# First lists built from raw x with one float-coded table, a bias table filled row by row, up weights kept in SBUF, and joined score tasks

**Trace summary.** One profiled execution on the slowest core, in us unless ns is written; L12 is line 12 of the kernel. 1 busy time (PEld: TensorE's weight loads), 2 busy tenths in 40 slices (PEclk: granted clock), 3 DMA queues, 4 the chain that ended last, 5 costly groups with the idle time before them and its releaser, 6 DMA issues.

```text
span 1146.5 us, 25281 instructions
## 1 busy us (share of the span) xinstructions
PE 949.4 (83%) x7694; PEld 773.5 (67%) x7694; DVE 751.3 (66%) x2650; ACT 605.4 (53%) x1630; POOL 623.1 (54%) x578
## 2 busy tenths in 40 slices
PE   1524999947999999989999899998998881999970
PEld 1513999946667676766776667776676661999970
DVE  4682222227999978898778897769769865333327
ACT  1201333325877778767788677777577561333320
POOL 2153444536777686557655378545385452455543
PEclk9996999988999999999999999999899995999995
DMA  7897788741577476100000000000000001777746
GB/s 206 128 99 252 205 210 209 204 94 31 106 125 123 82 134 117 17 10 30 1 2 2 1 20 20 2 2 1 3 32 6 1 20 57 206 206 212 206 141 194
DMA packets 105951, 106.57 MB, mean 93 GB/s; under 512 B 10034, under 2 KB 77748, under 8 KB 105824
## 3 DMA queue, kind: packets, MB, share of 16 engines
q1 hardware_dynamic: 96720, 86.41, 31.7%
q0 software_dynamic: 9104, 18.57, 7.2%
HBM read 65.22 MB, written 40.24 MB: 92 GB/s over the span
## 4 chain that ended last, share of the span: by engine, by line
PE 62%; DVE 20%; issue 6%; DMA 4%; ACT 3%; POOL 2%; another core or an unknown queue 1%; DVEq 1%; SPq 0%; POOLq 0%; ACTq 0%
PE bank L1366 11%; PE bank L1376 11%; PE bank L1438 10%; PE bank L1447 9%; PE bank L1463 9%; PE bank L1470 4%; DVE prob L1256 2%; DVE x_sb L1216 2%; PE bank L1299 2%; PE bank L1358 1%; PE bank L1301 1%; PE bank L1300 1%; DVE x_sb L1134 1%; DVE pT L1269 1%; ACT prob L877 1%
## 5 line engine op out<-in xcount | busy, mean ns | idle before, releaser
L791 POOL TENSOR_TENSOR prob<-prob,rsum 128x256 f32<-128x256 f32 (+3 forms) x256 | 315.2, 1257 | 197.4 <-DVE rsum L1263 196.7
L877 ACT ACTIVATE prob<-prob,negmax 128x384 f32<-128x384 f32 (+3 forms) x512 | 282.1, 553 | 95.6 <-DVE negmax L1256 93.4
L1256 DVE CUSTOM_DVE_ANT_0 prob<-bank,bias_tab 128x384 f32<-128x384 f32 (+3 forms) x512 | 230.7, 484 | 55.0 <-PE bank L1438 52.4
L836 ACT ACTIVATE hT<-bank 128x512 f32<-128x512 f32 x144 | 86.0, 597 | 254.4 <-PE bank L1366 254.4
L1438 PE MATMUL bank<-kst,qst 64*128 64x256 f32 (+2 forms) x1536 | 178.8, 350 | 29.8 <-DVE negmax L1256 15.0
L1447 PE MATMUL bank<-ident,prob 128*128 128x128 f32 x1280 | 187.9, 281 | 2.1 <-ACT pT L884 1.9
L1438 PEld LDWEIGHTS bank<-kst,qst 64*128 64x128 f32 x1536 | 116.7, 187 | 86.4 <-issue 47.3
L1123 DVE COPY yo<-bank 128x128 f32<-128x128 f32 x144 | 42.0, 292 | 194.4 <-PE bank L1376 175.6
L1447 PEld LDWEIGHTS bank<-ident,prob 128*128 128x128 f32 x1280 | 146.0, 143 | 34.1 <-issue 17.3
L1463 PE MATMUL bank<-pT,vst 128*64 128x256 f32 x1280 | 164.9, 391 | 0.8 <-ACT pT L884 0.7
L1366 PE MATMUL bank<-xrT,w1t 128*128 128x128 f32 x1152 | 155.9, 279 | 2.3 <-DMA w1t<-L_ffn_fc_w 2.2
(11 more groups left out here) (217 smaller groups left out, 1161.9 us busy)
## 6 DMA issues: line engine op xcount, KB each, us to landing
w1t<-L_ffn_fc_w SPq DMA_DIRECT2D x144, 256.0 KB
slot_dram<-fill SPq DMA_DIRECT2D x15, 975.0 KB
bias_dram<-hg SPq DMA_DIRECT2D x1, 5120.0 KB, 54.7
xr<-slot_dram SPq DMA_DIRECT2D x72, 65.0 KB
y_dram<-yo SPq DMA_DIRECT2D x72, 64.0 KB
bias_tab<-bias_dram SPq DMA_DIRECT2D x1, 4096.0 KB, 13.3
in_tile<-y_dram SPq DMA_DIRECT2D x8, 512.0 KB, 4.8
slot_dram<-fill SPq DMA_DIRECT2D x2, 1040.0 KB
```

What stands on the lines that cost most here:

```text
L791: g.tensor_tensor(out=pv, in0=pv, in1=rsum[:, n % 8, hs].unsqueeze(2).to_broadcast([P, 2, (n % QT + 1) * P]), op=ALU.mult).then_inc(norm_d ...
L836: a.activation(hT[:, n % 2, :], bank[2 + n % 2][:], ACT.Gelu).then_inc(gelu_done, 1)
L877: a.activation(prob[n % 8][:, h, :], prob[n % 8][:, h, :], ACT.Exp, scale=-1.0, bias=negmax[:, i % 8:i % 8 + 1], accum_out=lsum[:, n % 8, ...
L1256: v.tensor_tensor_reduce(out=prob[n % 8][:, h, :], in0=BANK_OF["S", b, n, h // 2][h % 2][:, 0:w], in1=bias_tab[:, HG * (n // QT) + h, SEQ ...
```

**Starting point.**

| what | value |
|---|---|
| time, median of 3 (lowest, highest) | 1147.75 us (1146.98, 1149.38) |
| the profiled execution: its time, its span | 1148.36 us, 1146.5 us |
| TensorE matmul busy | 949.4 us (83%) |
| VectorE busy | 751.3 us (66%) |
| GpSimd busy | 623.1 us (54%) |
| ScalarE busy | 605.4 us (53%) |
| chain that ended last, by engine | TensorE 62%, VectorE 20%, issue 6%, DMA 4%, ScalarE 3%, GpSimd 2% |
| mean DMA rate over the span | 93 GB/s |
| first up matmul of the first half, of the second half | at 104.0 us, at 971.9 us |

**Computes.**

```python
E, K = 8, 2; HEADS, DIM_HEADS = 16, 64            # fc_w [8,128,512], proj_w [8,512,128]
def ffn(x):                                        # x: [4096, 128]
    gates = softmax(x @ gate_w)
    top_v, top_i = top_k(gates, 2);  top_v /= sum(top_v)
    h = gelu(einsum('nd,edf->enf', x, fc_w))
    eo = einsum('enf,efd->end', h, proj_w)
    return sum over the 2 chosen experts of eo * top_v
def attn(x):                                       # one K/V head shared by 16 query heads
    q = (x @ Wq) * DIM_HEADS**-0.5;  k, v = split(x @ Wkv)
    sim = q @ k.T + rel_emb[bucket(i - j)] * DIM_HEADS**0.5    # causal, 512 x 512
    return (softmax(sim) @ v) @ Wout + bout
x = x + 0.5 * ffn(layernorm(x))
x = x + attn(layernorm(x))
x = x + 0.5 * ffn(layernorm(x))
```

**Patch.**

- The transposes for the logits read x itself, not normalised x. The gate weights have their column means taken off (a matmul with a matrix of 1/128), and the difference of the two best logits is multiplied by the reciprocal deviation later. ScalarE makes the normalised x for the gather.
- The two best experts are searched in two parts, tiles 0 to 23 and 24 to 31.
- One table in place of two holds the pair number, coded in the upper 16 bits of a float. GpSimd's product is gone; VectorE values the first half of the pairs, ScalarE the second.
- The bias table is written from the rows in SBUF, one DMA per partition, during the first feed-forward half; the DRAM copy is gone, and the row is made after the lists.
- All up weights are loaded into SBUF at the start, and again after attention; VectorE copies the tile's expert from there.
- In attention, for query tiles 0 and 1 the two score tasks of a unit are one task that uses two banks, not twice two.
- The weight DMAs that GpSimd issues wait for the last quarter of x.

```diff
+            brow_buf = fb("brow_buf", [H, SEQ + P])
+            gate_c = fb("gate_c", [P, E])
+            shift = fb("shift", [P, TILES])
+            w1_sb = fb("w1_sb", [P, E, F])
+            w1t = fb("w1t", [P, 2, F])
+            early = bias_tab[:].rearrange("p h s -> p (h s)")
+            xn = early[:, 0:TILES * D].rearrange("p (t d) -> p t d", d=D)
...
+        def products(t):
+            return [(0, 1)] if t < 2 else [(0,), (1,)]
+        def product_of(t, c):
+            return 0 if t < 2 else c
...
+                    for pairs in products(t):
+                        task(("S", b, n, pairs[0]), {"pe": (0.68, 0.68, 0.5, 0.66)[t]},
+                             [("KL", b), ("T", *earlier(b, n, 8), t)] + [("QL", b, g, c) for c in pairs], "front", None, 2)
                     for h in range(HG):
-                        task(("TTR", b, n, h), {"dve": (0.28, 0.41, 0.55, 0.68)[t]}, [("S", b, n, h // 2), ("EXP", *earlier(b, n, 2), h)],
-                             None, (("S", b, n, h // 2), h % 2))
+                        s_task = ("S", b, n, product_of(t, h // 2))
+                        others = [("TTR", b, n, h - 2)] if len(products(t)) == 1 and h >= 2 else []
+                        task(("TTR", b, n, h), {"dve": (0.28, 0.41, 0.55, 0.68)[t]}, [s_task, ("EXP", *earlier(b, n, 2), h)] + others,
+                             None, (s_task, h % 2) if others or len(products(t)) == 2 else None)
...
+            sp.dma_start(w1_sb[:], fc_w.rearrange("e d f -> d e f")).then_inc(w1_in, 16)
...
+            def bias_sp(p):
+                if p == 0:
+                    sp.wait_ge(brow_done, 1)
+                    sp.wait_ge(xn_out, 64)
+                    sp.wait_ge(split_lo, 4)
+                sp.dma_start(bias_tab[p:p + 1, :, :], brow[:, P - 1 - p:P - 1 - p + SEQ]).then_inc(bias_in, 16)
...
+                if r:
+                    sp.wait_ge(proj_done, BATCH * NU)
+                    sp.dma_start(w1_sb[:], fc_w.rearrange("e d f -> d e f")).then_inc(w1_in, 16)
                 sp.wait_ge(route_done, r + 1)
                 if r:
                     for z in range(2):
                         sp.wait_ge(slot_out[z], 16 * PAIRS // 2)
                 for n in range(ETILES):
-                    sp.reg_load(expert_row, etile[0:1, n:n + 1])
-                    e = sp.snap(expert_row, min_val=0, max_val=E - 1)
-                    if n >= 4:
-                        sp.wait_ge(up_ps, r * ETILES + n - 3)
                     if r:
+                        if n >= 4:
+                            sp.wait_ge(xrT_ps, ETILES + n - 3)
                         sp.reg_load(slot_row, rowi[0:1, n:n + 1])
                         row = sp.snap(slot_row, min_val=0, max_val=E * ROWS)
                         if n >= 4:
                             sp.wait_ge(sidx_done, n - 3)
                         sp.dma_start(xr[:, n % 4, :], slot_dram[ds(row, P), :]).then_inc(xr_in[n % 4], 16)
-                    sp.dma_start(w1t[:, n % 4, :], fc_w[ds(e, 1), :, :].rearrange("a d f -> d (a f)")).then_inc(w1_tile[n % 4], 16)
                     if r == 0 and n >= 7:
                         y1_out_sp(n - 7)
+                    if r == 0 and 0 <= n - 4 < P // 2:
+                        for p in (2 * (n - 4), 2 * (n - 4) + 1):
+                            bias_sp(p)
...
+            g.iota(pair_bits[:], pattern=[[P, PAIRS]], base=EXPONENT * P, channel_multiplier=1).then_inc(const_done, 1)
...
+            gp.wait_ge(x_in[3], 16)
...
-                for c in range(TOPK):
-                    own = slice(c * TILES, (c + 1) * TILES)
-                    gp.wait_ge(tiles_done, c + 1)
-                    g.tensor_tensor(out=which[:, own, 1, :], in0=which[:, own, 0, :],
-                                    in1=tile_val[:, own].unsqueeze(2).to_broadcast([P, TILES, ETILES]),
-                                    op=ALU.mult).then_inc(pool_onehot, 1)
+                gp.wait_ge(split_lo, 4)
...
+                everything = slice(0, TILES)
                 act.wait_ge(const_done, 13)
-                ln_act(0, slice(0, TILES))
-                with act.Fori(0, TILES // 8) as i:
-                    for u in range(2):
-                        act.wait_ge(xnT_ps, i * 2 + (u + 1))
-                        a.activation(xngT[:, u, :], bank[u][:], ACT.Copy).then_inc(xnT_sb, 1)
+                a.activation(shift[:, 0:1], eps_t[:], ACT.Copy)
+                for i in range(TILES // 4):
+                    act.wait_ge(xnT_ps, i + 1)
+                    a.activation(xngT[:, i % 2, :], bank[i % 2][:], ACT.Copy).then_inc(xnT_sb, 1)
+                    if i == 4:
+                        ln_log(0, everything)
+                    if i == 5:
+                        ln_exp(0, everything)
+                act.wait_ge(rstd_done, 1)
+                for t in range(TILES):
+                    a.activation(xn[:, t, :], x_sb[:, t, :], ACT.Identity, scale=rstd[:, t:t + 1], bias=shift[:, t:t + 1]).then_inc(xn_done, 1)
...
+                act.wait_ge(tiles_done, 2)
+                for j in range(TILES, PAIRS):
+                    a.activation(which[:, j, 1, :], which[:, j, 0, :], ACT.Copy, scale=pair_val[:, j:j + 1]).then_inc(valued_done, 1)
...
+                inverse_deviation(ln_ln, 0, slice(0, TILES))
+                v.scalar_tensor_tensor(out=shift[:], in0=mean[:], scalar=-1.0, in1=rstd[:], op0=ALU.mult, op1=ALU.mult).then_inc(rstd_done, 1)
+                for t0, t1, logits in ((0, FIRST_PART, bank[2]), (FIRST_PART, TILES, bank[6])):
+                    part, nt = slice(t0, t1), t1 - t0
+                    bc = lambda t: t.unsqueeze(2).to_broadcast([P, nt, E])
+                    dve.wait_ge(logit_ps, t1)
+                    lg = logits[:, 0:nt * E].rearrange("p (t e) -> p t e", e=E)
+                    rev = rev8[:].unsqueeze(1).to_broadcast([P, nt, E])
+                    src = lg
+                    for c in range(TOPK):
...
+                    v.tensor_tensor(ohb[:, part, :], oh[:, 0, part, :], oh[:, 1, part, :], ALU.add).then_inc(hot_done, 1)
+                step_done(v.tensor_tensor(wtmp[:, 0, :], top[:, 1, :], top[:, 0, :], ALU.subtract))
+                v.tensor_tensor(wtmp[:, 0, :], wtmp[:, 0, :], rstd[:], ALU.mult).then_inc(lg_diff, 1)
...
-                dve.wait_ge(xn_out, 64)
-                async_done(v.tensor_tensor(tilef[:], pos[:], posf[:, 0, :], ALU.subtract))
-                dve.wait_ge(split_lo, 4)
-                waited()
+                step_done(v.tensor_tensor(tilef[:], pos[:], posf[:, 0, :], ALU.subtract))
                 choices = [slice(c * TILES, (c + 1) * TILES) for c in range(TOPK)]
                 for own in choices:
                     v.tensor_tensor(which[:, own, 0, :], tile_start[:].unsqueeze(1).to_broadcast([P, TILES, ETILES]),
-                                    tilef[:, own].unsqueeze(2).to_broadcast([P, TILES, ETILES]),
-                                    ALU.is_equal).then_inc(tiles_done, 1)
-                for c, own in enumerate(choices):
-                    async_done(v.tensor_tensor(in_tile[:, own, :], iota_p[:].unsqueeze(1).to_broadcast([P, TILES, P]),
-                                               posf[:, 0, own].unsqueeze(2).to_broadcast([P, TILES, P]), ALU.is_equal))
-                    waited()
-                    dve.wait_ge(pool_onehot, c + 1)
-                    v.tensor_scalar(which[:, own, 0, :], which[:, own, 0, :], pair_val[:, c:c + 1], None,
-                                    ALU.mult).then_inc(onehot_done, 1)
-                dve.wait_ge(brow_out, 16)
+                                    tilef[:, own].unsqueeze(2).to_broadcast([P, TILES, ETILES]), ALU.is_equal).then_inc(tiles_done, 1)
+                dve.wait_ge(tiles_done, 1)
+                async_done(v.tensor_tensor(which[:, choices[0], 1, :], which[:, choices[0], 0, :],
+                                           pair_val[:, choices[0]].unsqueeze(2).to_broadcast([P, TILES, ETILES]), ALU.mult))
+                for own in choices:
+                    v.tensor_tensor(in_tile[:, own, :], iota_p[:].unsqueeze(1).to_broadcast([P, TILES, P]),
+                                    posf[:, 0, own].unsqueeze(2).to_broadcast([P, TILES, P]), ALU.is_equal).then_inc(onehot_done, 1)
                 step_done(v.tensor_tensor(ecmp, tile_start[:].unsqueeze(2).to_broadcast([P, ETILES, E]),
                                           ends[:].unsqueeze(1).to_broadcast([P, ETILES, E]), ALU.is_ge))
                 step_done(v.tensor_reduce(out=etf[:], in_=ecmp[:, :, 0:E - 1], op=ALU.add, axis=AX))
                 async_done(v.tensor_copy(etile[:], etf[:]))
+                dve.wait_ge(inv_ps, 1)
+                waited()
+                v.tensor_scalar(gidx[:], bank[5][:, 0:ETILES].bitcast(I32), 16, ROWS - 1, ALU.logical_shift_right,
+                                ALU.bitwise_and).then_inc(route_done, 1)
+                dve.wait_ge(route_done, 1)
                 dve.wait_ge(lg_exp, 1)
```

(104 more changed lines are left out.)

60 lines of the change are left out of this document (21 added, 39 removed).

**After the run.** Run time went down by 2.3%.

The changed kernel took 1121.46 us (median of 9, 1114.62 to 1124.76) against 1147.43 us for the kernel before (median of 10). The ratio is 0.9766, with a 95% interval of 0.9743 to 0.979: faster by 2.3%, about 26 us. The profiled execution has a span of 1116.8 us, 29.7 us under the 1146.5 us of before.

What follows compares the result with a forecast made beforehand. The prediction took serial waits for the lists, then TensorE at about 2.0 us a tile, to bound the first feed-forward half. 1147.75 less 38 for lists and 3 for attention gave about 1107 us, range 1092 to 1122.

Steps and rivals of the forecast that it cites:

- the first lists: Start of the kernel, up to the first up matmul: earlier logits, search, list and gather together save 38 us.
- The tile table: In the first lists: after 39.5 us it takes 5.0 us, and later steps make the list ready near 60 us.
- The last step: From ready list to first up matmul: gather with bias row beside it, about 6.5 us against 10.7, 4 us saved.
- the pace of the first feed-forward half: From the first up matmul on: TensorE sets it at about 2.0 us a tile, with no change expected.
- The strongest other side: 128 bias transfers take 320 us against about 140 of cover; attention starts late, near 1250 us; little weight, slower 0.07.
- The attention term: Attention's 768 narrow score matmuls show 20.4 us of waits; joining pairs may give back 3 us, or cost that.
- The second half: Second feed-forward half: its weights load while the last scatters run and should be hidden; no saving or cost counted.

**Why the prediction came out as it did.**

The forecast was 1107 us, from 38 us saved in the lists, 3 in attention and nothing elsewhere. The measured time is 1121.46 us: the right way, but 14 us above. The kernel became faster because the first lists end 40.1 us sooner and attention takes 16.6 us less; the first feed-forward half took 29.5 us of that back. Two errors of opposite sign met: the 29.5 us were forecast as nothing, and attention gave 13.6 us more than forecast. The stated range ended at 1122 us, so the time lies half a microsecond inside it. With 3 us from attention it would have been about 1135 us. That it lies inside is luck.

**The main cause of the gain is the first lists.** The forecast said 38 us: raw x is transposed as soon as it lands, the search runs under TensorE, one table replaces two, and the wait for the bias store and the weight transfer goes. The traces show 40.1 us: the first up matmul moved from 104.0 to 63.9 us. The steps were near, and small errors cancelled. The prefix sums began at 29.0 us in place of 50.2, 21.2 us sooner, where 20 were forecast; then one conversion on VectorE took 2.26 us in place of 0.21, which the forecast did not have. The tile table was forecast at 39.5 us and came at 40.3; the list was forecast near 60 us and was ready at 58.9. The last step was a little too dear: 6.5 us forecast from the list to the first up matmul, 5.0 measured. No kernel was run with these parts alone. The 40.1 us are the difference of two traces for all of them together, and what each is worth is argued from the rows, not shown by a run.

**The step that failed is the pace of the first feed-forward half.** The forecast said that TensorE sets the pace there, and that it expected no change in it. The half took 185.7 us where it had taken 156.2, and 29.5 us of the gain went there. The cause is the new way to fill the bias table, 128 transfers that each write 32 KB into one partition. With the transfers left out the half took 154.9 us and the kernel 1097.7 us. With the same transfers in another order, each going four partitions on, the half took 157.9 us and the kernel 1094.97 us. So neither the bytes nor their number matter, but which partitions follow each other. With neighbours two transfers apart and partitions 32 apart in a row, the half took 193.1 us. So partitions p and p + 32 disturb each other as neighbours do. In the changed kernel the packets sat in the DMA engines, which then looked busy (a share of 0.81 at 86 GB/s, against 0.41 at 101 GB/s in steps of four). The packets of the result stores took 101 ns each in place of 29. The gathers behind them landed after 8.2 us in the middle, up to 11.1, in place of 3.3 in steps of four, and TensorE, with four buffers at 1.9 us a tile, can bear about 7 us. That is the chain: transfers in a row to one place, held-up engines, late gather, TensorE without rows.

The Trainium skill, page "SBUF — State Buffer", section "Door 1: The DMA port swizzle", puts partitions 0 to 3 and 32 to 35 on one port and gives a port 27.2 GB/s; by that figure 32,768 bytes take an estimated 1.2 us. The three orders agree with the grouping. The rate is not settled by these traces. The 128 transfers were issued between 62.5 and 213.1 us, 1.18 us apart, but that is the pace of the tiles, two transfers to each; in steps of four they were 1.01 us apart. From the start of the first piece of a transfer to the end of its last, the packet records have 1.20 us in the middle for the changed kernel and 0.41 us in steps of four, which is shorter than the estimate.

**The strongest other side named the right transfers and the wrong victim.** The forecast's way to a slower kernel was transfers of 2.5 us each, 320 us in all against 140 us of cover, with a late start of attention, and 0.07 for slower. No row stood behind the 2.5 us. The transfers did end in time: the last was issued at 213.1 us, and attention's first transpose came at 254.0 us, behind the last store and the gathers of the results. The price was paid before that, by the gathers of the half itself. What was missing was the question of whom a slow transfer holds up meanwhile: it shares its engines with everything else.

**The attention term was mis-sized.** The forecast gave 3 us, read from 20.4 us of waits before the narrow score matmuls. Attention gave 16.6 us: 10.6 by joining and 6.0 by the granted clock. Joined alone, in the kernel before, the tasks brought 12.1 us (ratio 0.9905), and attention went from 673.0 to 657.8 us; with them undone alone in the changed kernel it took 672.5 us in place of 656.4. But the clock differs between these executions: it was at its lower level (1.2 GHz) for 20.7 us of attention before the change and 6.8 us after it. Three other kernels with the joined tasks had 20.5 or 20.6 us at that level, and their attention took 662.1 to 662.8 us. So at the same clock joining is worth 673.0 - 662.4 = 10.6 us. Their matmuls also became shorter: 768 of them took 70.9 us busy before and 59.3 us after, 305 and 293 ns each (295 at the clock of before), and TensorE was busy for 616.3 us of attention in place of 631.2 (622.0 at the clock of before). Counted in the traces, TensorE goes into or out of the half-height score form 304 times in attention, not 370; that is 10.6 / 66 = 0.16 us a change, if all of it is due to that, which is not shown. (Changes between all three of its forms there, 128 x 64 included, went from 471 to 423.) The Trainium skill, page "TensorEngine Tiling (Array Packing)", section "Key Properties", says that a change of tiling mode drains TensorE; that would make matmuls beside a change longer, and the busy times agree with it.

**The second half** was forecast as unharmed by the 2 MB reload of up weights. From the end of attention to the end of the kernel 208.1 us became 206.4: right.

In sum, for the profiled executions: -40.1 + 29.5 - 0.8 - 16.6 - 1.7 = -29.7 us, the difference of the spans.

**What to carry to other kernels.**

- Before many small transfers are put beside a busy stage, ask where in SBUF each one lands. Here a row of transfers into neighbouring partitions, and one store out of sixteen partitions, held up everything else in the DMA engines. If such transfers must be, let successive ones go to different groups of partitions: that order alone took the kernel from 2.3% faster to 4.8% faster than before.
- A term "hidden under another stage" has two prices: whether it ends in time, and what it does to the transfers that the stage itself needs. Ask how late the stage's own transfers may be (buffers times the time of a tile), and compare MB with the share of the engines in the queues' lines.
- Waits before a group of instructions are not all that regrouping can save; look at the mean time of one as well. And compare two traces of a stage at the same granted clock, or with a third one that has it.

**What the hardware showed that was not expected.**

- The same 14464 packets and 8.93 MB cost 51.2% or 19.4% of 16 DMA engines over 180 us, by the order of their destination partitions alone.
- Attention with the same schedule took 656.4 to 657.8 us with about 7 us at the lower clock level, and 662.1 to 662.8 us with 20.5 us at it.
- A store from few partitions is slow too: with the bias table made through DRAM during the first half, 5 MB out of 16 partitions took 55.3 us beside the gathers, 95 GB/s (5,242,880 bytes / 55.3 us). Stores of 512 KB out of 128 partitions landed after 3.2 us in the kernel before, 164 GB/s. The Trainium skill, page "SBUF — State Buffer", section "Door 1: The DMA port swizzle", has 104 GB/s, measured there, for partitions 0 to 15; the trace is near it. The bias store of the kernel before, the same bytes, took 54.7 us, from 35.05 to 89.7 us, and its end is what VectorE waited 7.50 us for in the first lists.
- VectorE's in_tile table took 8.19 us while GpSimd multiplied its table beside it and 4.42 us right after (kernel before); with GpSimd idle two of them took 8.68 us.
